# A graph layer with routed experts on one core: state products by single heads, three expert weight units split earlier, two store semaphores

## What was changed

1. The state product of two heads becomes two products of 64 columns of K and 65 of v, each into its own half of the PSUM partitions; the buffer of v holds the column of ones once for each head, and the copy out of PSUM reads accordingly (not shown).
2. Of the eight late weight units, three are split during `sout`, into slots 14, 15 and 13; five stay in the routed stage. Expert 4 gets slots 14 and 15, and a second half of expert 7 slot 13, so the order of the units in memory changes, and VectorE computes for each tile a number from which TensorE takes the slot and the unit to wait for. `acc` moves from slot 13 into the region of `y`. The loops of `sout` on ScalarE and VectorE are unrolled.
3. The stores of the two `acc` buffers count on two semaphores, so an add waits only for the earlier stores of its own buffer.

```diff
-VW = 130
+HEAD = 64
+VW = 2 * (HEAD + 1)
...
-LATE = 8
+LATE = 5
+MID_SLOTS = (14, 15, 13)
+HOMES = 8
...
-SLOT_EIN, SLOT_SIN, SLOT_SOUT, SLOT_LATE = 0, 4, 11, 16 - LATE
+SLOT_EIN, SLOT_SIN, SLOT_SOUT, SLOT_LATE = 0, 4, 11, 8
...
-        acc = slots(13).put("acc", [P, 2, D], F32)
...
         got = r.put("got", [128, 2, 2 * HID], F16)
+        acc = region(r.at, 2 * D * 4).put("acc", [P, 2, D], F32)
         y = r.put("y", [128, 2, D], F32)
...
-            pool.memset(vbuf[:, :, :, 128:VW], 1.0).then_inc(const_ok, 1)
+            pool.memset(vbuf[:, :, :, :].rearrange("p b a (h c) -> p (b a h) c", h=2)[:, :, HEAD:HEAD + 1], 1.0)\
+               .then_inc(const_ok, 1)
...
-            pool.wait_ge(acc_out, 16 * T)
+            for b in range(2):
+                pool.wait_ge(acc_out[b], 16 * T // 2)
...
-            for u in range(7, 2 * EXPERTS - LATE):
-                split_hi(U_EXP + u, u)
+            split_hi(U_EXP + 7, 7)
 
             def sout(i):
                 for b in range(2):
                     t = 2 * i + b
                     act.wait_ge(so_done, t + 1)
-                    act.dma_start(out[bass.ds(t * P, P), :], acc[:, b, :]).then_inc(acc_out, 16)
+                    act.dma_start(out[bass.ds(t * P, P), :], acc[:, b, :]).then_inc(acc_out[b], 16)
...
             sout(0)
             turned_hi(0, 0)
-            with act.Fori(1, T // 2) as i:
+            act.wait_ge(slots_ok, 1)
+            act.wait_ge(si_lo, 24)
+            for i in range(1, T // 2):
+                if i <= 3:
+                    split_hi(U_EXP + 7 + i, MID_SLOTS[i - 1])
                 sout(i)
...
-            def routed(i, units):
+            def routed(i, units=0):
                 for b in range(2):
                     turned_hi(i, 1) if b == 0 else turned_hi(i + 1, 0)
-                    if units:
-                        split_hi(2 * i + (U_LATE + b), 2 * i + (SLOT_LATE + b), (U_LATE + b) % 2)
+                    if b < units:
+                        split_hi(2 * i + (U_LATE + b), 2 * i + (SLOT_LATE + b))
                     weighted(i, b)
-            routed(0, True)
-            with act.Fori(1, LATE // 2) as i:
-                routed(i, True)
-            with act.Fori(LATE // 2, MAX_TILES // 2) as i:
-                routed(i, False)
+            routed(0, 2)
+            routed(1, 2)
+            routed(2, 1)
+            with act.Fori(3, MAX_TILES // 2) as i:
+                routed(i)
...
-                dve.tensor_copy(eidt[:, :], eids[:, 0:JW]).then_inc(eid_ok, 1)
+
+            def expert_homes():
+
+                eids = rt[0:1, 10:12, :, :].rearrange("p a t e -> p (a t e)")
+                e, home, need = (eids[:, JW * k:JW * (k + 1)] for k in range(3))
+                fifth, last = thr[0:1, 0:JW], padw[0:1, 0:JW]
+                link(dve.tensor_scalar(home, e, 4.0, 3.0, ALU.is_equal, ALU.mult))
+                link(dve.tensor_scalar(fifth, e, 4.0, None, ALU.is_gt))
+                link(dve.tensor_tensor(home, home, e, ALU.add))
+                link(dve.tensor_tensor(home, home, fifth, ALU.subtract))
...
+                dve.tensor_copy(eidt[:, :], home).then_inc(eid_ok, 1)
...
                     dve.wait_ge(so_ps, t + 1)
-                    if later(i, b):
-                        dve.wait_ge(acc_out, 16 * t)
+                    if later(i, b, 2):
+                        dve.wait_ge(acc_out[b], 16 * i)
                     dve.scalar_tensor_tensor(out=acc[:, b, :], in0=ps[0:P, 6 + b, :], scalar=1 / (S_H * S_W),
                                              in1=x_sb[:, t, :], op0=ALU.mult, op1=ALU.add).then_inc(so_done, 1)
...
-            with dve.Fori(1, T // 2) as i:
+            for i in range(1, T // 2):
                 sout(i)
...
+                if i <= 3:
+                    split_lo(U_EXP + 7 + i, MID_SLOTS[i - 1])
...
                 for a in range(KB):
-                    ins = pe.matmul(ps[:, 6 + a // 2, (a % 2) * VW:(a % 2 + 1) * VW],
-                                    kbuf[:, t % 2, a * 128:(a + 1) * 128], vbuf[:, t % 2, a, :],
-                                    start=t == 0 and a % 2 == 0, stop=True, skip_group_check=True)
+                    for h in range(2):
+                        ins = pe.matmul(ps[HEAD * h:HEAD * (h + 1), 6 + a // 2, (a % 2) * (HEAD + 1):(a % 2 + 1) * (HEAD + 1)],
+                                        kbuf[:, t % 2, a * 128 + HEAD * h:a * 128 + HEAD * (h + 1)],
+                                        vbuf[:, t % 2, a, h * (HEAD + 1):(h + 1) * (HEAD + 1)],
+                                        start=t == 0 and a % 2 == 0, stop=True, skip_group_check=True)
...
-                e = pe.value_load(eidt[0:1, bass.ds(j, 1)], min_val=0, max_val=EXPERTS - 1)
+                homed = pe.value_load(eidt[0:1, bass.ds(j, 1)], min_val=2 * HOMES, max_val=2 * EXPERTS * HOMES + EXPERTS - 1)
+                home = homed % HOMES
...
-                pe.wait_ge(w_lo, e * 2 + U_EXP + 2)
+                pe.wait_ge(w_lo, (homed >> 3) + U_EXP)
                 product(ps[:, b, :], lambda h, k: heT[b][:, h, k, :],
-                        lambda h, k: weight(e * 2 + k // 4, h, k % 4), HB).then_inc(ex_ps, 1)
+                        lambda h, k: weight(home * 2 + k // 4, h, k % 4), HB).then_inc(ex_ps, 1)
...
-    weights += [units(a["L0_ffn_expert_out_weight"][e].T) for e in in_turn]
+    halves = _np.concatenate([units(a["L0_ffn_expert_out_weight"][e].T) for e in in_turn])
+    weights += [halves[:10], halves[15:], halves[10:15]]
```

More of the change, by code:

```diff
@@ L238, in gps_layer @@
         wk_in, wv_in, wk_hi, wk_lo = sem("wk_in"), sem("wv_in"), sem("wk_hi"), sem("wk_lo")
-        b2_in, hid_out, acc_out, pad_out = sem("b2_in"), sem("hid_out"), sem("acc_out"), sem("pad_out")
+        b2_in, hid_out, acc_out, pad_out = sem("b2_in"), sem("hid_out"), [sem("acc_out0"), sem("acc_out1")], sem("pad_out")
         const_ok, const2_ok = sem("const_ok"), sem("const2_ok")
@@ L340, in _ @@
                 sp.dma_start(stage[:, u % 2, :], d["weights"][u]).then_inc(stage_in, 16)
-            sp.wait_ge(acc_out, 16 * T)
+            for b in range(2):
+                sp.wait_ge(acc_out[b], 16 * T // 2)
             sp.wait_ge(pad_out, 32)
@@ L558, in values @@
                     act.wait_ge(kv_used, t - 1)
-                act.activation(vbuf[:, b, :, 0:128], ps[0:P, V_BANK[t], :].rearrange("p (a c) -> p a c", a=KB), ACT.Copy,
+                act.activation(vbuf[:, b, :, :].rearrange("p a (h c) -> p a h c", h=2)[:, :, :, 0:HEAD],
+                               ps[0:P, V_BANK[t], :].rearrange("p (a h c) -> p a h c", a=KB, h=2), ACT.Copy,
                                scale=1 / (S_X * S_W * N_NODES)).then_inc(v_done, 1)
@@ L778, in _ @@
             turned_hi(0, 0)
-            with act.Fori(1, T // 2) as i:
+            act.wait_ge(slots_ok, 1)
[3 more added lines that the diff above has]
+                    split_hi(U_EXP + 7 + i, MID_SLOTS[i - 1])
                 sout(i)
-            act.wait_ge(acc_out, 16 * T)
-            act.wait_ge(slots_ok, 1)
+            for b in range(2):
+                act.wait_ge(acc_out[b], 16 * T // 2)
             def weighted(i, b):
@@ L1030, in _ @@
             link(dve.memset(kvd[:, :, :], 0.0))
-            for h, lo in ((0, 0), (1, 64)):
-                rows = slice(lo, lo + 64)
-                got_kv = ps[rows, 6:8, 0:2 * VW].rearrange("p b (a c) -> p b a c", a=2)
+            for h in range(2):
+                lo, rows = HEAD * h, slice(HEAD * h, HEAD * (h + 1))
+                got_kv = ps[rows, 6:8, 0:VW].rearrange("p b (a c) -> p b a c", a=2)
                 held = kvd[rows, :, :].rearrange("p (b a) c -> p b a c", b=2)
-                dve.tensor_scalar(held[:, :, :, lo:lo + 64], got_kv[:, :, :, lo:lo + 64], float(N_NODES), None, ALU.mult)
-                ins = dve.tensor_copy(held[:, :, :, 128 + h:129 + h], got_kv[:, :, :, 128:129])
+                dve.tensor_scalar(held[:, :, :, lo:lo + HEAD], got_kv[:, :, :, 0:HEAD], float(N_NODES), None, ALU.mult)
+                ins = dve.tensor_copy(held[:, :, :, 2 * HEAD + h:2 * HEAD + h + 1], got_kv[:, :, :, HEAD:])
             ins.then_inc(kvd_ok, 1)
@@ L1248, in place_choices @@
                 link(dve.tensor_reduce(eids[:, 0:JW], hits, AX.X, ALU.add))
-                dve.tensor_copy(eidt[:, :], eids[:, 0:JW]).then_inc(eid_ok, 1)
+            def expert_homes():
[6 more added lines that the diff above has]
+                link(dve.tensor_tensor(home, home, fifth, ALU.subtract))
+                link(dve.tensor_scalar(need, e, 2.0, 2.0, ALU.mult, ALU.add))
+                link(dve.tensor_tensor(need, need, fifth, ALU.add))
+                link(dve.tensor_scalar(last, e, 7.0, None, ALU.is_equal))
+                link(dve.tensor_tensor(need, need, last, ALU.subtract))
+                link(dve.scalar_tensor_tensor(out=home, in0=need, scalar=float(HOMES), in1=home, op0=ALU.mult, op1=ALU.add))
+                dve.tensor_copy(eidt[:, :], home).then_inc(eid_ok, 1)
```

(20 more changed lines are left out.)

## The program it belongs to

```python
xn = _layernorm(x)
x = x + gnn(xn, edge_index, W1, b1, W2, b2) + mix(xn, Wq, Wkv)    # 1250 nodes x 512
# in mix (8 heads of 64):
Q, K = elu(q) + 1.0, elu(k) + 1.0
KV = einsum('nshd,nshv->nhdv', K, v / N)                           # the state of each head
Z = 1.0 / (einsum('nlhd,nhd->nlh', Q, K.sum(axis=1)) + EPS)
out = einsum('nlhd,nhdv,nlh->nlhv', Q, KV, Z) * N
# then, on flat = layernorm(x):
out_shared = swiglu(flat @ shared_in_w.T) @ shared_out_w.T + shared_out_b
disp, topv = two experts of the 4 of the best of 2 groups, weights normalised
h_expert = swiglu(flat @ expert_in_w.T)                            # one for all experts
for e in range(8):
    routed = routed + comb[:, e:e + 1] * (h_expert @ expert_out_weight[e].T)
result = x + out_shared + routed
```

## The kernel as it stood

| what | value |
|---|---|
| median of 3 runs | 701.82 us (701.16 to 702.06) |
| profiled execution: its time, its span | 699.24 us, 697.5 us |
| PE busy | 678.6 us (97%) |
| DVE, ACT, POOL busy | 311.9, 295.8, 201.3 us |
| mean granted TensorE clock | 0.994 |
| chain that ended last, by engine | PE 80%, DMA 9%, ACT 3%, DVE 3%, issue 3% |

### One profiled run, no edit

The page is one execution under the profiler, slowest core; times in us unless marked ns, Lnnn a source line. Parts: engine busy times, 40 slices in busy tenths (PEclk is TensorE's granted clock), DMA queues, the critical chain, the costliest instruction groups (busy, mean ns, idle before and its releaser), DMA issues.

```text
span 697.5 us, 12223 instructions
## 1 busy us (share of the span) xinstructions
PE 678.6 (97%) x3961; PEld 413.0 (59%) x3962; DVE 311.9 (45%) x700; ACT 295.8 (42%) x432; POOL 201.3 (29%) x218
## 2 busy tenths in 40 slices
PE   8999999999999999999999999998998999999995
PEld 3667776685556666666655555555654454555552
DVE  5898887468365553433306775421115332111110
ACT  5776555413375564545515434420006443222220
POOL 3301000059200111111212342340006555544432
PEclk9999999999999999999999999999999999999998
DMA  9510000005342232001110322234116886555653
GB/s 255 152 62 1 1 1 1 1 16 179 124 148 94 68 115 88 30 29 45 44 60 1 121 101 81 76 116 156 49 55 203 250 223 147 123 127 130 135 105 45
DMA packets 17760, 65.58 MB, mean 94 GB/s; under 512 B 2354, under 2 KB 2694, under 8 KB 13755
## 3 DMA queue, kind: packets, MB, share of 16 engines
q1 hardware_dynamic: 6929, 35.40, 15.5%
q0 software_dynamic: 7776, 21.24, 13.7%
q10 hardware_dynamic: 3018, 8.46, 3.7%
HBM read 49.80 MB, written 15.28 MB: 93 GB/s over the span
## 4 chain that ended last, share of the span: by engine, by line
PE 80%; DMA 9%; ACT 3%; DVE 3%; issue 3%; POOL 1%; POOLq 0%; ACTq 0%; SPq 0%; DVEq 0%
PE ps L1413 63%; DMA stage<-weights 6%; PE ps L1587 6%; PE ps L1516 4%; PE ps L1733 2%; PE ps L1570 1%; DMA out<-acc 1%; PE ps L1448 1%; PE ps L1637 1%; ACT wslots L508 1%; DMA got<-hid,gcur 1%; DVE wslots L822 1%; DMA x_sb<-x 1%; PE ps L1460 1%; PE ps L1628 0%
## 5 line engine op out<-in xcount | busy, mean ns | idle before, releaser
L1413 PE MATMUL ps<-wslots,heT 128*128 x648 | 145.2, 381 | 1.6 <-issue 0.8
L1413 PE MATMUL ps<-wslots,fT 128*125 128x512 f16 x480 | 107.1, 380 | 0.3
L1413 PEld LDWEIGHTS ps<-wslots,heT 128*128 128x128 f16 x648 | 63.2, 98 | 73.0 <-issue 4.0
L1413 PE MATMUL ps<-fT,wslots 128*128 128x417 f16 (+1 forms) x576 | 102.4, 340 | 0.0
L822 DVE SCALAR_TENSOR_TENSOR wslots<-stage,wslots 128x2048 f16<-128x2048 f32 (+1 forms) x30 | 70.2, 2342 | 41.4 <-ACT wslots L508 41.4
L1413 PEld LDWEIGHTS ps<-wslots,fT 128*125 128x125 f16 (+1 forms) x480 | 64.4, 136 | 35.6 <-DVE fT L1133 0.5
L1413 PEld LDWEIGHTS ps<-fT,wslots 128*128 128x128 f16 x576 | 55.9, 97 | 45.4
L429 POOL TENSOR_TENSOR he<-h,he 125x512 f16<-125x512 f32 x20 | 23.1, 1156 | 157.0 <-ACT he L699 157.0
L508 ACT ACTIVATE wslots<-stage 128x2048 f16<-128x2048 f32 (+1 forms) x30 | 57.0, 1905 | 21.7 <-DMA stage<-weights 19.2
L474 POOL DMA_INDIRECT out<-y,scur x27 | 48.0, 1778 | 62.7 <-ACT y L792 42.5
L1381 DVE COPY heT<-ps 128x1024 f16<-128x1024 f16 x27 | 18.6, 690 | 96.0 <-PE ps L1733 96.0
(11 more groups left out here) (244 smaller groups left out, 889.1 us busy)
## 6 DMA issues: line engine op xcount, KB each, us to landing
stage<-weights SPq DMA_DIRECT2D x31, 1024.0 KB, 4.9
hid<-he ACTq DMA_DIRECT2D x10, 500.0 KB
out<-acc ACTq DMA_DIRECT2D x10, 250.0 KB
x_sb<-x SPq DMA_DIRECT2D x1, 1120.0 KB
x_sb<-x SPq DMA_DIRECT2D x1, 672.0 KB
out<-pad ACTq DMA_DIRECT2D x2, 256.0 KB, 2.2
x_sb<-x SPq DMA_DIRECT2D x1, 448.0 KB
got<-hid,gcur POOLq DMA_INDIRECT x27, 4.8
```

Of the source, the lines that this page charges most:

```text
L1413: ins = pe.matmul(out_ap, left(lh, k), right(rh, k), start=start and k + lh + rh == 0, stop=stop and k == blocks - 1 and lh == 1)
```

## A guess before measuring

The prediction took TensorE, busy for 97% of the span, as the bound. Savings of 4.5 us (state products), 1.8 (shared sum) and 5.0 (routed stage) summed to 11.3 us, giving 690.5 us, range 685.5 to 696.

## On the chip

The median went from 701.49 us (four runs, 699.44 to 702.06) to 692.31 us (four runs, 692.04 to 692.77); the ratio is 0.99, with a 95% interval of 0.9877 to 0.9922. The two medians are 9.2 us apart.

A forecast was written before the change was run, and what follows sets the result against it.

The forecast's parts named there:

- State products: Each tile's state, 0.98 us of TensorE: neighbouring halves run side by side, saving 0.45 us in ten tiles, 4.5 us.
- Shared sum: TensorE's stop while an add waits for the previous tile's store goes with two semaphores, saving 1.8 us.
- Routed stage: From 522.26 to 689.00 us, 8.4 us are lost to the chain of loads; earlier splits give back 5 us.
- the chain of weight loads: Routed stage: six loads ending one after the other, 7.5 us each against 6.09 per tile, cause the 8.4 us lost.
- three loads would be left: Routed stage: with three units split earlier, three loads remain and end near 551, up to 4 us behind the fifth tile.
- The strongest way to a slower time: Smaller state products each hold TensorE as long, 0.98 us more in ten tiles; splits delay adds; about 709 us; slower 0.04.

The follow-up runs named there:

- the halves in turn: Against the changed kernel, each tile's state products ran all four of the lower column half first, then all four of the upper; 693.89 us in one run.

## Review

### Why the direction and the range held, and where the terms were off

The change makes the kernel 6.8 us faster (699.42 to 692.61 us; ratio 0.9901, 0.9883 to 0.9919). The main cause is three savings of about equal size on TensorE's own path: with the two store semaphores alone the kernel took 2.0 us less, with those and the state products by heads 4.4 us less, and the three weight units moved out of the routed stage are worth the last 2.4 us. The forecast was 690.5 us, within 685.5 to 696, from 11.3 us of savings; the first measured median was 692.31. Its range held, but its sum was 4.5 us too high. That the first median came within 1.8 us of it was partly luck: the forecast counted from 701.82 us, which lay 2.4 us above the 699.42 of more runs.

- *State products: forecast 4.5 us, measured 2.2.* The mechanism was right. Two products in different column halves do run side by side: with the same products reordered so that neighbours share a half, a tile again took 1.00 us, and 2.15 of the 2.22 us were lost. The size was off for two reasons. Sixteen smaller records take 0.62 us, not half of 0.98: their pairs follow each other at 58 ns, half of the 112 ns before, but the start and the run-out of the group stay (0.27 us, 0.30 before). And a gap of 0.09 us comes ahead of them, so a tile ends 0.29 us earlier and not 0.45 (from the start of the product before it, 1.00 us becomes 0.71). The other reason is VectorE: one early wait of TensorE for the normalised rows grew from 0.54 to 1.06 us and gave 0.5 us back. The Trainium skill ("TensorE: Matmul & The Clock Gate", section "Measured speedup vs the span model") measured 2.38 times for three column tiles; this trace agrees that column tiles overlap, with 0.98 to 0.62 us, 1.6 times for two, in float32.

- *Shared sum: forecast 1.8 us, measured 2.0.* This held. The stop of 1.83 us for the store of the tile before went, from sum to routed stage it takes 60.04 us instead of 62.08, and the three splits and loads placed there gave nothing back: with and without them the stretch lasts 60.04 us.

- *Routed stage: forecast 5 us of 8.4 lost, measured 2.4.* The step that failed is the one that put the whole loss down to the chain of weight loads. With the last six loads left out, the stage went from 166.9 to 161.8 us: 5.1 us are theirs, and 3 us and more are not. The loss lies in two places. From the transposes of the sixth tile to the end TensorE took 143.0 us before, 139.8 after and 140.1 without the six loads. So the three units moved out gave back all that the loads cost there, 3.2 us. That three loads would be left was right, but that they would still cost up to 4 us behind the fifth tile was not: TensorE had no stop there any more. Up to the sixth tile it took 23.9 us before, 24.6 after and 21.7 without the loads, and of this nothing came back. There TensorE stops for the gathered rows of the fifth tile, 2.27 us before and 2.22 after. Without any load the stop is still 1.14 us, set by the row of split, weighting, scatter issue, index copy and gather, whose gather is issued 10.47 us into the stage in all three kernels. The rest of the stop is its transfer: 5.43 us before, 5.62 after, 4.31 without the loads. Behind the longer stop, in the two former, comes a product at a lower clock, some 1.7 us more (told in the last section).

- *What holds the rest.* Running the first weighting ahead of the first split cut the stop from 2.2 to 0.85 us, and the time stayed (693.34 against 692.61 us), because the next splits then got their weights 1.6 and 2.5 us later and TensorE stopped one tile on. Of the first 1.6 us, 0.9 was a later start of the load and the rest a longer load, 6.14 us instead of 5.36, with the gather beside it. Gathers, scatters and weight loads slow each other there: from 522 to 580 us the gathers took a median of 5.5 us before and 4.3 with the six loads left out, and the scatters into the output 6.0 and 4.8. The Trainium skill ("DMA: Bandwidth & Descriptors", section "Issuing engines are not separate DMA queues") says that transfers of all issuing engines run on the same 16 DMA engines and interleave; these times agree.

- *A small cost that the forecast left out.* Every second tile of the routed stage now takes 0.06 to 0.11 us longer, some 0.8 us in all: its product starts 0.95 to 0.99 us behind the start of its transposes instead of 0.89. With the units undone, the tiles of the second half of the stage do not show this. That the new arithmetic on the slot number causes it is likely from where it stands, but was not tried.

- *The strongest way to a slower time,* small products that each hold TensorE as long as the large ones, did not come about: sixteen records took 0.62 us, not 1.96. Its price was added up wrongly as well: 0.98 us more in ten tiles and no gain elsewhere is 711.6 us, not 709.

### What to carry to other kernels

Two small products that fill different column halves of the array gain only when they are neighbours: order them by turns, and price the gain at less than half of the old time, as the start and the end of the group stay (here 0.98 us became 0.62, or 0.71 with the gap ahead). Before putting a stage's whole loss down to the wait that the chain shows, ask which of its stops would stand without it: take that wait's transfers out and look. Where loads and gathers run side by side, moving loads out of the stage helped here, while reordering within it only moved the stop to the next tile.

### What the runs showed of the hardware that was not expected

After the early stop of the routed stage, one product ran 7.04 us in the changed kernel, and 5.35 us in the one with the three units split late again. Busy time by stretch for 530 to 545 us (PE, PEld, DVE, ACT, POOL, granted clock, DMA share, GB/s), the changed kernel first, then that other one:

```profile
530.00:545.00 15.00, 12.47 (x73) 6.19 (x72) 5.97 (x4) 7.10 (x6) 10.50 (x9) 0.89 0.96 280
```

```profile
530.00:545.00 15.00, 11.85 (x78) 6.21 (x77) 5.97 (x4) 8.39 (x7) 11.23 (x9) 1.00 0.93 271
```

The granted clock was 0.89 in the first, a mean over time at 2.4 GHz and some at 1.2, and 1.00 in the second. The stops ahead were nearly the same, 2.22 and 2.12 us. So a stop of that size costs 1.7 us more in some executions than in others. The kernel before, the changed kernel in both profiled executions and the one with the semaphores alone paid it (0.89 in the same stretch each). The length of the stop alone does not decide it: with the weighting ahead of the split a product took 7.04 us behind a stop of 1.34 us, and with the halves in turn one took 5.35 us behind a stop of 1.64 us. What decides it stays open. The slow product is part of what stays of the routed stage's loss.

The time of the kernel before scattered by 8.5 us in 18 runs, but on another chip by 3.2 us in 11; with the six loads left out it scattered by 0.4 us in four, and the changed kernel by 1.4 us in six. That late loads bring the scatter fits these, but was not shown: the numbers of runs differ, and the kernel with all eight late units but by-head state products ran within 2.7 us in seven.
